# Held weight loads and a new order of calls in a two-modality cross-attention kernel

### What does this kernel compute?

```python
def _cma(x1, x2, ...):                 # x1: (16, 256, 512), x2: (16, 256, 256)
    scale = e ** (-0.5)                # e = 512
    x1n = _ln(x1, ln1_g, ln1_b)
    x2n = _ln(x2, ln2_g, ln2_b)
    q = x1n @ Wq + bq
    k = x2n @ Wk + bk
    v = x2n @ Wv + bv
    attn = jax.nn.softmax(jnp.einsum('bqe,bke->bqk', q, k) * scale, axis=-1)
    ctx = jnp.einsum('bqk,bke->bqe', attn, v)
    return ctx @ Wo + bo

out_a = _cma(text, audio, ...)         # modality 0
out_v = _cma(text, video, ...)         # modality 1
output = out_a + out_v + text
residual = output
output = _ln(output, ln_g, ln_b) @ fc_W + fc_b
return output + residual
```

### Which lines change?

The load of the first half of vo(0) waits for the first bank of the second M, and with it whatever stands behind it in SyncE's list. In the list of loads qk(1,0) goes ahead of the two contexts, and vo(0,1) and fc go ahead of vo(0,0), which is followed by vo(1,1) and vo(1,0). The lists of TensorE, ScalarE, VectorE and GpSimd get a new order in the middle of the kernel. No operation is added or dropped.

```diff
@@ -236,6 +236,8 @@
 
             def load_vo(m, h):
                 half = slice(h * EC // 2, (h + 1) * EC // 2)
+                if m + h == 0:
+                    sp.wait_ge(M_full, DC + 1)
                 sp.dma_start(vo[m][:, half, :],
                              a[f"vo{m}"].rearrange("(c p) n -> p c n", p=P)[:, half, :]).then_inc(vo_loaded[m][h], 16)
 
@@ -262,18 +264,18 @@
             load_qk(0, 2)
             load_qk(0, 3)
             load_x(1)
+            load_qk(1, 0)
             load_ctx(0)
             load_ctx(1)
-            load_qk(1, 0)
             load_qk(1, 1)
             load_biases()
             load_qk(1, 2)
             load_qk(1, 3)
-            load_vo(0, 0)
             load_vo(0, 1)
             load_fc()
+            load_vo(0, 0)
+            load_vo(1, 1)
             load_vo(1, 0)
-            load_vo(1, 1)
             store(0)
             store(1)
             store(2)
@@ -492,8 +494,8 @@
             turn_z1(1)
             joined_weights(1, 2)
             joined_weights(1, 3)
+            project_batch(0, 1)
             key_term(0)
-            project_batch(0, 1)
             project_batch(1, 1)
             turn_z2(0)
             turn_z2(1)
@@ -506,8 +508,8 @@
             row_term_columns()
             scores(1)
             project(3)
+            output_weights(0)
             turn_probs(0)
-            output_weights(0)
             scores(2)
             turn_probs(1)
             scores(3)
@@ -656,8 +658,8 @@
             hi_z1(0, 0)
             hi_z1(0, 1)
             hi_z1(0, 2)
+            bias_product(0, 3)
             hi_z1(0, 3)
-            bias_product(0, 3)
             hi_M(0, 0)
             hi_M(0, 1)
             hi_M(0, 2)
@@ -668,53 +670,53 @@
             query_product(0, 3)
             bias_product(1, 0)
             bias_product(1, 1)
-            bias_product(1, 2)
             hi_z1(1, 0)
             hi_z1(1, 1)
             hi_z1(1, 2)
             hi_z1(1, 3)
+            bias_product(1, 2)
+            bias_product(1, 3)
             hi_M(1, 0)
             hi_M(1, 1)
             hi_M(1, 2)
-            bias_product(1, 3)
             hi_M(1, 3)
-            hi_vo(0, 3)
             query_product(1, 0)
             query_product(1, 1)
             query_product(1, 2)
+            query_product(1, 3)
+            hi_fc(0)
             evict_t(0)
-            query_product(1, 3)
+            hi_fc(1)
             evict_z2(0)
-            hi_fc(0)
+            evict_z2(1)
+            evict_t(1)
+            hi_fc(2)
+            evict_z2(2)
+            hi_vo(0, 2)
             hi_vo(0, 0)
             hi_vo(0, 1)
-            hi_fc(1)
-            evict_z2(1)
-            evict_t(1)
-            hi_vo(1, 0)
-            evict_z2(2)
-            hi_vo(1, 1)
             row_terms()
             hi_vo(1, 3)
+            evict_z2(3)
+            hi_vo(1, 0)
+            hi_fc(3)
+            hi_vo(0, 3)
             hi_vo(1, 2)
-            hi_vo(0, 2)
             exp(0)
-            hi_fc(2)
+            exp(1)
             normalise(0)
-            exp(1)
-            evict_z2(3)
+            hi_vo(1, 1)
             normalise(1)
+            hi_WA(0)
             evict_probs(0)
-            hi_fc(3)
-            hi_WA(0)
             evict_probs(1)
             exp(2)
             normalise(2)
             exp(3)
+            hi_WA(1)
             evict_probs(2)
-            hi_WA(1)
+            normalise(3)
             hi_row(1)
-            normalise(3)
             hi_WA(2)
             hi_WA(3)
             evict_probs(3)
@@ -922,42 +924,42 @@
             lo_M(0, 1)
             lo_M(0, 2)
             lo_M(0, 3)
-            norm_x(1)
             ctx_moments(0)
             ctx_moments(1)
+            norm_x(1)
             lo_z1(1, 0)
+            norm_ctx(0)
             lo_z1(1, 1)
             lo_z1(1, 2)
             lo_z1(1, 3)
-            norm_ctx(0)
-            norm_ctx(1)
-            key_term(0)
             lo_M(1, 0)
             lo_M(1, 1)
             lo_M(1, 2)
+            lo_M(1, 3)
+            norm_ctx(1)
+            key_term(0)
             output_row(0, 0)
-            lo_M(1, 3)
             output_row(0, 1)
-            lo_vo(0, 1)
+            linear_row(0)
             output_row(0, 2)
             key_term(1)
+            lo_fc(0)
             output_row(0, 3)
             lo_vo(0, 0)
             output_row(1, 0)
+            lo_vo(0, 1)
+            row_terms()
+            row_max(0)
             evict_t(2)
-            row_max(0)
-            row_terms()
+            row_max(1)
             exp_biases(0)
-            linear_row(0)
-            row_max(1)
-            invert(0)
             exp_biases(1)
             output_row(1, 1)
             lo_vo(0, 2)
-            linear_row(1)
+            invert(0)
+            lo_vo(0, 3)
+            output_row(1, 2)
             invert(1)
-            output_row(1, 2)
-            lo_vo(0, 3)
             evict_t(3)
             lo_WA(0)
             row_max(2)
@@ -967,17 +969,17 @@
             invert(2)
             row_max(3)
             exp_biases(3)
+            linear_row(1)
             linear_row(2)
-            lo_fc(0)
             invert(3)
+            lo_fc(1)
             linear_row(3)
-            lo_fc(1)
+            lo_fc(2)
+            shift_row(1)
             lo_WA(1)
-            shift_row(1)
-            lo_fc(2)
             shift_row(2)
+            lo_WA(2)
             lo_fc(3)
-            lo_WA(2)
             shift_row(3)
             lo_WA(3)
             lo_c(0)
@@ -1078,8 +1080,8 @@
             rstd_x(1)
             sum_products(0)
             rstd_ctx(0)
+            sum_bias_products(1)
             rstd_ctx(1)
-            sum_bias_products(1)
             sum_products(1)
             lo_vo(1, 0)
             lo_vo(1, 2)
```

### Where does the old version spend its time?

The page is one execution under the profiler, slowest core; times in us unless marked ns, Lnnn a source line. Parts: engine busy times, 40 slices in busy tenths (PEclk is TensorE's granted clock), DMA queues, the critical chain, the costliest instruction groups (busy, mean ns, idle before and its releaser), DMA issues.

```text
span 95.8 us, 1430 instructions; the slowest of 8 cores (94.8 to 95.8 us)
## 1 busy us (share of the span) xinstructions
PE 90.3 (94%) x468; PEld 76.4 (80%) x468; DVE 58.7 (61%) x132; ACT 48.8 (51%) x100; POOL 37.8 (39%) x48
## 2 busy tenths in 40 slices
PE   5995997999999999999999999999999999999980
PEld 5993885988899875788788888888877888888870
DVE  1015469980999049999858999752316855763230
ACT  5201459334389999999836793455503343520000
POOL 6003043598031660700794323055952675640000
PEclk9999999999999999999999999999999999999999
DMA  2989999999999620000000000000000000002241
GB/s 46 321 162 288 239 310 338 359 292 292 304 340 345 229 108 0 7 0 0 0 0 0 0 0 0 7 0 0 0 0 0 0 0 3 0 29 87 110 153 66
DMA packets 4477, 10.62 MB, mean 111 GB/s; under 512 B 499, under 2 KB 755, under 8 KB 4470
## 3 DMA queue, kind: packets, MB, share of 16 engines
q1 hardware_dynamic: 4326, 10.51, 35.2%
q10 hardware_dynamic: 144, 0.02, 0.1%
HBM read 9.48 MB, written 1.05 MB: 110 GB/s over the span
## 4 chain that ended last, share of the span: by engine, by line
PE 77%; DMA 14%; SPq 5%; issue 1%; DVE 1%
PE prod L287 35%; PE turn L287 35%; DMA qk<-in_qk_dram 14%; SPq L235 2%; SPq L228 2%; SPq L231 1%; PE turn L461 1%; PE prod L370 1%; PE prod L461 1%; PE prod L422 1%; PE turn L422 1%; PE turn L370 1%; PE turn L317 1%; DVE z L898 1%; PE prod L359 0%
## 5 line engine op out<-in xcount | busy, mean ns | idle before, releaser
L287 PE MATMUL prod<-qk 128*128 128x258 f32 x64 | 15.3, 390 | 1.1 <-DMA qk<-in_qk_dram 1.0
L287 PEld LDWEIGHTS prod<-qk 128*128 128x128 f32 x64 | 12.1, 196 | 3.3 <-DMA qk<-in_qk_dram 1.7
L287 PE MATMUL turn<-z1T,M 128*128 128x256 f32 (+1 forms) x72 | 12.5, 326 | 0.5 <-DVE M L744 0.5
L1008 POOL TENSOR_TENSOR vo_lo<-vo,vo_hi 128x770 fp32r<-128x770 f32 x4 | 7.9, 1982 | 10.6 <-DVE c_row L841 10.6
L287 PEld LDWEIGHTS turn<-z1T,M 128*128 128x128 f32 x72 | 10.3, 188 | 2.1 <-DVE M L744 0.9
L1011 POOL TENSOR_TENSOR u_prod<-u_prod 128x514 f32<-128x514 f32 x6 | 7.2, 1192 | 11.9 <-ACT u_prod L545 11.6
L545 ACT ACTIVATE u_prod<-qk 128x257 f32<-128x257 f32 x8 | 4.0, 507 | 10.2 <-DMA qk<-in_qk_dram 7.3
L741 DVE TENSOR_TENSOR z1T<-turn,z1T 128x256 fp32r<-128x256 f32 (+1 forms) x10 | 4.2, 472 | 6.0 <-ACT z1T L545 6.0
L545 ACT ACTIVATE vo_hi<-vo 128x770 fp32r<-128x770 f32 x8 | 6.4, 835 | 0.5 <-DMA vo<-in_vo_dram 0.5
L741 DVE TENSOR_TENSOR vo_lo<-vo,vo_hi 128x770 fp32r<-128x770 f32 x4 | 3.9, 982 | 3.9 <-ACT vo_hi L545 3.9
L287 PE MATMUL turn<-ones 128*128 128x128 f32 x22 | 5.1, 428 | 1.1 <-DVE ones L902 1.1
(11 more groups left out here) (134 smaller groups left out, 199.8 us busy)
## 6 DMA issues: line engine op xcount, KB each, us to landing
qk<-in_qk_dram SPq DMA_DIRECT2D x8, 385.0 KB, 11.5
vo<-in_vo_dram SPq DMA_DIRECT2D x4, 770.0 KB, 17.9
x_in<-in_x_dram SPq DMA_DIRECT2D x2, 512.0 KB, 8.4
fcW<-in_L_xattn_fc_W_dram SPq DMA_DIRECT2D x1, 1024.0 KB, 20.0
out_dram<-z SPq DMA_DIRECT2D x3, 256.0 KB, 2.1
z<-in_ctx_dram SPq DMA_DIRECT2D x1, 512.0 KB, 12.3
z<-in_fside_BxSxS_dram SPq DMA_DIRECT2D x1, 512.0 KB, 13.4
out_dram<-z SPq DMA_DIRECT2D x2, 128.0 KB, 1.8
```

Source lines behind the costliest of these rows:

```text
L287: return nc.tensor.matmul(out, l, r, start=start, stop=stop)
L1008: return nc.gpsimd.tensor_tensor(out, in_, h.bitcast(F32), ALU.subtract)
```

### How long did it take before?

| quantity | value |
|---|---|
| time, median of 2 runs | 97.62 us (97.55 to 97.69) |
| profiled execution: its own time | 97.64 us |
| its span (slowest core, number 2) | 95.8 us |
| spans of the 8 cores | 94.8 to 95.8 us |
| TensorE busy | 90.3 us (94%) |
| VectorE busy | 58.7 us (61%) |
| ScalarE busy | 48.8 us (51%) |
| GpSimd busy | 37.8 us (39%) |
| last matmul ends at | 93.02 us |
| read from HBM | 9.48 MB |

### Did it help?

Slower: a run takes 1.5% more time than it did.

The changed kernel takes 98.89 us (median of 12 runs) against 97.52 us for the kernel before, run beside it (median of 10). The ratio is 1.0147, 95% interval 1.0118 to 1.0176: slower by about 1.4 us. Eleven runs lie between 98.44 and 99.49 us.

The account below looks back on a forecast made before the run. The prediction took TensorE, with no idle time from 19.35 us to the last matmul, as the bound. It summed 97.62 - 0.4 + 0.15 = 97.37 us, predicting 97.4 us with a range of 96.7 to 98.2 us.

Parts of the forecast that it names:

- 0.15 us for small new stalls: Whole kernel: a charge of 0.15 us added to the forecast for small new stalls from the new orders.
- 0.4 us won from the short waits ahead of scores(1): TensorE's stream from 19.35 us: at most 0.80 us of short waits, partly hidden by running matmuls, so 0.4 us won.
- the wait of 0.27 us for the second M's weights: TensorE's weight-load side: 0.27 us waiting for the second M's first weights, counted among the short waits to take back.
- The other two, 0.20 and 0.33 us: TensorE's weight-load side: waits of 0.20 us for the turned z2 and 0.33 us for the row terms.
- norm_x(1) behind both contexts' moments still fits: Ahead of the second M: z1 ready at about 22.1 us, and TensorE wants it at 22.94 us.
- the held value loads land by about 35 us: Three held loads, 2.37 MB at 307 GB/s: start about 26 us, land by about 35; ScalarE reads the last near 40.
- turn_probs(0) moves behind output_weights(0): ScalarE gets about 1.3 us more ahead of exp(0), but turn_probs(0) moves 2.8 us later, so it fits.
- The strongest way to a slower kernel: Held loads 3 us later, ScalarE stalls before hi_vo(1,3), TensorE waits about 2 us before turn_probs(0): 99.6 us.

### Why was the prediction wrong?

The kernel became slower by 1.4 us because GpSimd now writes the low part of vo(1, 0) (its split) just when VectorE comes to r_sb, the row terms that the first exp needs. VectorE's two r_sb instructions, four elements wide, then wait for GpSimd: 1.67 to 2.01 us in place of 0.36 to 0.59 us, on all eight cores. Everything behind them on VectorE comes later, and TensorE waits up to 1.1 us in output_weights(0) for the low parts of vo(0, 2) and vo(0, 3). With one added wait that keeps GpSimd off r_sb, the changed kernel took 97.76 us, a ratio of 0.9995 (0.9961 to 1.0030) to the kernel before. With the same collision put into the kernel before, and nothing else, that took 98.90 us (1.0131). That ScalarE's new order brings the split there is read from the traces: in the changed kernel the split is released by ScalarE's high part of vo(1, 0) on all eight cores, in the kernel before by VectorE. No run moved that one call alone.

Why the two engines meet so hard is shown by which instructions were hit. r_sb is a tensor_scalar from SBUF to SBUF, and it stood still until GpSimd's instruction, which reads two operands in SBUF, was over. The reductions and additions that read PSUM ran beside the same GpSimd instruction at their usual 0.68 and 0.74 us. With the held loads released, the first r_sb on the slowest core began ahead of GpSimd and took 0.23 us; the second, behind it, took 1.87 us. The Trainium skill, page "SBUF — State Buffer", section "Who interferes with whom", says that one of VectorE's two pairs of SBUF ports is shared with GpSimd, that a VectorE instruction in a 2-port mode, which a tensor_scalar can enter, contends with GpSimd for it, and that whoever of the two issues first gets the pair for the whole instruction, while the other blocks fully. The traces agree: in every kernel with the collision r_sb's wait ends only with GpSimd's instruction of 1.8 us, and is not a share of it. In which mode r_sb ran no run shows.

Point by point:

- The step that failed is the last term of the sum, "0.15 us for small new stalls". Between the first matmul of scores(1) and the first of scores(2), where the same work is done in both kernels, the loss measured 1.00 us on the median core (7.88 to 8.88 us) and 1.73 us on the slowest. The rows that the forecast used give each engine its time as if it ran alone, while moving the high part of vo(1, 0) on ScalarE moved an instruction of GpSimd onto one of VectorE.
- The other term of the sum, 0.4 us won from the short waits ahead of scores(1), does not show either. TensorE had indeed nothing but such waits to give back there, at a granted clock of 1.00. But the wait of 0.27 us for the second M's weights stood on one of the eight cores only, the slowest. The other two, 0.20 and 0.33 us, are not gained: from the start of the second M to that of scores(1) TensorE now takes 20.32 us on the median core; before it took 20.29 us there, and 20.59 us on the core with the 0.27 us. With the collision taken away the kernel was as fast as before (0.9995), with no win clear of the noise.
- That norm_x(1) behind both contexts' moments still fits was right. It ran from 20.54 to 21.84 us and TensorE took its result at 22.59 us without a wait.
- That the held value loads land by about 35 us was wrong by about 4 us on the slowest core, where the last landed at about 39.2 us: the forecast counted 307 GB/s, and from 25.84 to 39.27 us this core moved 200 GB/s. The forecast looked only at ScalarE, which had no wait for them. VectorE had one: 1.8 to 4.6 us idle. This was mostly slack: with the hold taken away the kernel took 98.73 us, a ratio of 1.0100 (1.0061 to 1.0139) against 1.0147 (1.0118 to 1.0176), so what the hold adds to the time is about a third of the loss by the middle values, and not clear of the noise. It shows only on the cores where the loads came last: from scores(1) to scores(2) TensorE took up to 9.62 us there, against 8.75 us without the hold.
- That turn_probs(0) moves behind output_weights(0), so that a later exp(0) fits, was right as far as it went: exp(0) came at 44.91 us in place of 41.34, and TensorE did not wait for it. It waited for what had taken its place, the low parts of vo(0), whose dates the forecast had not worked out. With the collision gone these parts are in time.
- The strongest way to a slower kernel that the forecast named, held loads that make ScalarE stand still, for 99.6 us, did not happen. ScalarE had no wait for a value load.

### What carries over to other kernels?

When a change reorders one engine, follow the releases one step further: which GpSimd instruction starts now, and is a short instruction of VectorE from SBUF to SBUF, on the way to TensorE, due in that time? In the trace such a wait is no idle time but an instruction that is far too long for its size, so compare durations of equal instructions between the two traces, and measure the distance between two fixed matmuls. A list of loads and the orders that read them belong together: the loads alone made the kernel slower by 5.4% and the orders alone by 2.9%, both together by 1.5%.

### What did the runs show that was not expected?

A short wait of TensorE can cost more than its length. With the new list of loads in the kernel before, TensorE stood still 3.72 us on the slowest core, and the granted clock fell in the stretch behind it. Windows of that run's slowest core:

```profile
34.00:36.00 2.00, 0.00 (x1) 0.01 (x1) 1.42 (x3) 1.20 (x3) 0.65 (x1) 1.00 0.98 385
36.00:40.00 4.00, 4.00 (x12) 3.17 (x13) 1.94 (x2) 4.00 (x7) 2.38 (x3) 0.65 0.13 52
40.00:44.00 4.00, 4.00 (x21) 2.68 (x20) 3.10 (x6) 3.19 (x5) 0.52 (x1) 0.92 0.00 0
```

The same matmuls in the kernel before, on its slowest core:

```profile
32.44 3.05 PE L287 MATMUL turn<-z1T,M 128*128 128x512 f32 x12
```

The mean of 0.65 is a mixture of the full level (2.4 GHz) and the half one (1.2 GHz); the twelve matmuls that take 3.05 us in the kernel before took 4.48 us. From 44 us on the clock was 1.00 again. The clock fell so on five of the eight cores, with waits at this place of 2.6 to 3.7 us; on three, with 1.5, 2.5 and 3.1 us, it stayed at 1.00, so the length of the wait alone does not decide it. The waits of about 1 us in the changed kernel left the clock at 1.00.

The collision goes both ways: while VectorE's own split of vo(0, 1), with two operands in SBUF, ran until 40.89 us, GpSimd's instruction, begun at 40.17 us, took 2.44 us in place of 1.82.
